# Attention scores and row maxima as 32-row TensorE tiles

## The diff under test

The 96 matmuls of the ST steps and those MX matmuls that handle a single head (stage 0 and stages 4 to 7, 40 matmuls) take only the 32 rows of their head from both operands, and are placed as a tile of 32 rows by 128 columns at these rows. The MX matmuls of several heads in stages 1 to 3 stay as they are. `kz` is still cleared and filled as before, and the order of steps stays. The line numbers of the profile are those of the kernel before: L1689 is the MX matmul, L1715 the ST matmul, L1732 the PV matmul.

```diff
                         if half == 0 and g < DIRECT:
                             for head in heads:
                                 pe.wait_ge(*kz_done(g, head))
+                        if len(heads) == 1:
+                            rows = slice(R * heads[0], R * heads[0] + R)
+                            last = t.matmul(bank_of(step)[:, at:at + w], q1[rows, g, i * P:(i + 1) * P], kz[rows, g, heads[0], 0:w],
+                                            start=True, stop=True, tile_position=(R * heads[0], 0))
+                            continue
                         last = t.matmul(bank_of(step)[:, at:at + len(heads) * w].rearrange("p (h k) -> p h k", k=w),
                                         q1[:, g, i * P:(i + 1) * P], kz[:, g, heads[0]:heads[-1] + 1, 0:w], start=True, stop=True)
                     last.then_inc(mx_filled, 1)
...
                     for j, i, tiles, at in units(half)[u]:
                         first = (i - 2 * half) * P
-                        last = t.matmul(st_ps[:, n % 2, at:at + tiles * P], kz[:, g, h, j * P:(j + 1) * P],
-                                        q2[:, s % 2, first:first + tiles * P], start=True, stop=True)
+                        rows = slice(R * h, R * h + R)
+                        last = t.matmul(st_ps[:, n % 2, at:at + tiles * P], kz[rows, g, h, j * P:(j + 1) * P],
+                                        q2[rows, s % 2, first:first + tiles * P], start=True, stop=True, tile_position=(R * h, 0))
                     last.then_inc(st_filled, 1)
```

## The program it belongs to

```python
# x: (8, 512, 128); 16 heads of 8; causal; f32
y = layernorm(layernorm(x), ln_w, ln_b)
q, k, v = einsum('bsd,hde->bhse', y, wq | wk | wv)
scores = einsum('bhse,bhte->bhst', q, k) / sqrt(8) + causal
attn = einsum('bhst,bhte->bshe', softmax(scores), v)
x = x + attn.reshape(..., 128) @ wo + layernorm(x)
# mixture of 8 experts (128 -> 512 -> 128), top 2 by gate, all experts computed
gate = layernorm(x) @ W_gate
mask = softmax(gate where gate >= second largest, else -inf)
h = relu(layernorm(x) @ W1 + b1)
x = x + ((h @ W2 + b2) * mask).mean(experts)
```

## Where the time went without the edit

| | |
|---|---|
| time, median of 3 runs | 112.25 us (111.72 to 112.29) |
| profiled execution | 112.44 us; span of its slowest core 110.7 us |
| TensorE matmuls | busy 105.3 us (95%), 852 instructions |
| TensorE weight loads | busy 92.2 us (83%), 852 |
| VectorE | busy 91.8 us (83%), 302 |
| GpSimd | busy 89.9 us (81%), 117 |
| ScalarE | busy 78.0 us (70%), 187 |
| chain that ended last | TensorE 70%, DMA 12%, GpSimd 7% |
| granted TensorE clock, slowest core | 1.000 |

### One profiled run, no edit

The page is one execution under the profiler, slowest core; times in us unless marked ns, Lnnn a source line. Parts: engine busy times, 40 slices in busy tenths (PEclk is TensorE's granted clock), DMA queues, the critical chain, the costliest instruction groups (busy, mean ns, idle before and its releaser), DMA issues.

```text
span 110.7 us, 2787 instructions; the slowest of 8 cores (109.0 to 110.7 us)
## 1 busy us (share of the span) xinstructions
PE 105.3 (95%) x852; PEld 92.2 (83%) x852; DVE 91.8 (83%) x302; ACT 78.0 (70%) x187; POOL 89.9 (81%) x117
## 2 busy tenths in 40 slices
PE   4999999999999999999999997999999999999991
PEld 4998788888978786768977997999999988988890
DVE  5857959898989998795899698899998967788881
ACT  0516588898799984899786695886988789948100
POOL 6595968999946499977797977599999989969940
DMA  3695021011546340671230147100026000000003
GB/s 64 123 243 147 0 56 36 12 36 36 131 141 162 84 89 4 181 145 55 95 90 14 34 121 294 30 0 3 6 87 289 8 0 0 0 6 0 0 0 95
DMA packets 9053, 8.07 MB, mean 73 GB/s; under 512 B 1304, under 2 KB 7504, under 8 KB 9040
## 3 DMA queue, kind: packets, MB, share of 16 engines
q1 hardware_dynamic: 8320, 7.58, 24.6%
q10 hardware_dynamic: 720, 0.33, 1.4%
HBM read 6.84 MB, written 0.28 MB: 64 GB/s over the span
## 4 chain that ended last, share of the span: by engine, by line
PE 70%; DMA 12%; POOL 7%; SPq 3%; issue 2%; DVE 2%; ACT 2%; DVEq 0%; POOLq 0%
PE st_ps L1627 7%; PE st_ps L1715 6%; DMA junk<-masks 6%; PE pv_ps L1732 5%; PE shared L1783 5%; DMA w_raw<-in_w_dram 5%; PE shared L1689 5%; PE shared L1785 4%; PE shared L1784 4%; PE pv_ps L1804 3%; PE st_ps L1804 3%; PE pv_ps L1802 3%; PE pv_ps L1801 3%; PE st_ps L1801 3%; PE st_ps L1802 3%
## 5 line engine op out<-in xcount | busy, mean ns | idle before, releaser
L1475 DVE CUSTOM_DVE_ANT_0 junk<-shared,mask 128x384 f32<-128x384 f32 (+2 forms) x64 | 28.2, 486 | 3.7 <-PE shared L1689 2.5
L1332 ACT ACTIVATE p<-st_ps 128x384 f32<-128x384 f32 (+1 forms) x48 | 24.1, 528 | 5.0 <-PE st_ps L1715 4.6
L1245 POOL TENSOR_TENSOR w_lo<-w_raw,w_hi 128x512 fp32r<-128x512 f32 x16 | 21.0, 1319 | 2.3 <-ACT w_hi L1344 1.5
L1239 POOL TENSOR_SCALAR_AFFINE_SELECT p<-p 128x256 f32<-128x256 f32 x32 | 13.3, 433 | 6.5 <-ACT p L1332 6.5
L1689 PE MATMUL shared<-kz,q 128*128 128x512 f32 (+3 forms) x49 | 18.1, 402 | 0.1
L1715 PE MATMUL st_ps<-q,kz 128*128 128x256 f32 x96 | 18.1, 281 | 0.0
L1715 PEld LDWEIGHTS st_ps<-q,kz 128*128 128x128 f32 x96 | 15.4, 189 | 2.7 <-ACT p L1332 1.1
L1132 POOL TENSOR_TENSOR kz<-p,kz 128x256 fp32r<-128x256 f32 (+1 forms) x15 | 14.1, 961 | 1.0 <-ACT p L1377 1.0
L1783 PE MATMUL shared<-x,w_lo 128*128 128x256 f32 (+1 forms) x44 | 13.7, 312 | 0.0
L1132 POOL TENSOR_TENSOR kz<-early,kz 128x256 fp32r<-128x256 f32 x15 | 12.1, 819 | 1.4 <-DVE early L1568 1.2
L1784 PE MATMUL shared<-x,w_hi 128*128 128x256 f32 (+1 forms) x44 | 13.0, 295 | 0.0
(11 more groups left out here) (160 smaller groups left out, 301.2 us busy)
## 6 DMA issues: line engine op xcount, KB each, us to landing
w_raw<-in_w_dram SPq DMA_DIRECT2D x16, 256.0 KB, 4.2
p<-masks SPq DMA_DIRECT2D x2, 768.0 KB, 7.5
kz<-x SPq DMA_DIRECT2D x24, 32.0 KB, 1.9
junk<-masks SPq DMA_DIRECT2D x2, 256.0 KB, 6.0
wqkv_s<-in_wqkv_dram ACTq DMA_DIRECT2D x1, 192.0 KB, 4.2
early<-in_x_dram SPq DMA_DIRECT2D x1, 128.0 KB, 4.2
out_dram<-xr SPq DMA_DIRECT2D x1, 128.0 KB, 1.9
early<-in_x_dram ACTq DMA_DIRECT2D x1, 64.0 KB, 3.0
```

Source lines behind the costliest of these rows:

```text
L1239: g.affine_select(out=v, in_=v, compare_op=ALU.is_ge, fill=0.0, base=0, pattern=[[0, 2], [1, P]], channel_multiplier=-1).then_inc(p_masked, 1)
L1245: g.tensor_tensor(w_lo[:, n, part], w_raw[:, step[1] % WRAW, :], w_hi[:, n, part].bitcast(F32), ALU.subtract).then_inc(w_lo_ready, 1)
L1332: a.activation(p[:, s % 2, h, 4 * u:4 * u + w // P, :].rearrange("p b q -> p (b q)"), st_ps[:, n % 2, 0:w], ACT.Exp, scale=scale).then_inc ...
L1475: last = v.tensor_tensor_reduce(out=junk[:, n % 2, part], in0=bank_of(step)[:, part], in1=mask[:, S - w:S], op0=ALU.add, op1=ALU.min, scal ...
```

## On the chip

The edit cost 23.0% of the run time.

The changed kernel takes 139.22 us (median of 4 runs, 137.83 to 140.05) against 112.27 us. The loss is 27 us. The ratio is 1.230, with a 95% interval of 1.224 to 1.237, if only fast runs are compared, in which both dies take about as long (here 137.83 and 138.43 us); the kernel before has slow ones too, two of 122.84 and 123.95 us beside the later runs, with clocks of 0.83 to 0.92 on the four cores of one die. The forecast was slower, 116.7 us, with a range of 110.5 to 121 us.

The account below looks back on a forecast made before the run. The prediction took TensorE to set the pace between about 16 and 58 us. Added changes of 11 us less 4 us of overlap left 7 us, 4.5 us reaching the end: 116.7 us, 8 times in 10 between 110.5 and 121 us.

Parts of the forecast that it names:

- the price of the tiles themselves: Score and maxima matmuls: time follows moving columns, 0.24 us per 512 score columns with 128 or 32 rows, so nothing saved.
- The reshaping: Between whole-array work and tiles: TensorE seems to run empty, 0.17 us a change, 65 added changes, 11 us.
- The net sum: Over the span: 11 us of changes less 4 us back, net 7 us, some hidden before 42 us, 4.5 us reaching the end.
- overlap: Within runs of tiles: some 35 neighbours at different heads could run side by side, 0.11 us each, 4 us back.

## Review

### Why the prediction was wrong

**The main cause was not in it.** The forecast priced the tiles at the clock of the kernel before, 1.00. With the change, the granted clock falls to 0.50, the lower of the two levels (1.2 GHz), on all eight cores, somewhere between 31 and 38 us, and comes back between 80 and 88 us; on the slowest core the last tiled score step starts at 82.5 us and the clock rises between 86 and 87 us. On two cores it also falls for some 3.5 us behind the first maxima tiles, and rises again while whole-array matmuls run. Of the 27 us that the change costs (112.27 to 139.22), 18.7 come back when only the number of rows is doubled: the same tiles with 64 rows in place of 32 took 120.5 us, with the clock at 1.00 on most cores. So the number of rows in the tiles decides here. It is not 32 rows as such: with tiles in only the second matmul of each score step, 8,192 columns instead of 36,352, the clock stayed at 1.00. The strongest evidence that the clock is the time is one execution of the kernel in which only the score matmuls were tiles: core 3 kept 1.000 and took 119.3 us, core 4 fell to 0.809 and took 143.2 us, with the same instructions.

**The step that failed** was the price of the tiles themselves. The forecast let 512 columns of scores take 0.24 us whether 128 rows or 32 hold data, so that the change by itself would cost nothing and only reshaping, the changes of the array between whole and tiles, could. At the same clock that holds: on a core that kept 1.00 with the score matmuls alone as tiles, matmuls of 256 columns in one run of tiles start 0.118 us apart, as two of them did on the whole array before (0.12 us). But in the changed kernel the clock didn't stay the same: the median score matmul went from 281 to 410 ns, and TensorE got through 5.5 matmul records per us at clock 0.50, where it did 7.4 at 1.00. That TensorE was busy was no protection: it was recorded busy for 50.00 of 50 us at clock 0.50. The Trainium skill (TensorE: Matmul & The Clock Gate, What's actually happening) says that the gate is set by how busy the engine has been of late. The two levels that the Trainium skill has there are the two seen here. By the recorded busy time, 50.00 of 50 us, it would have been the upper one; the measured 0.50 decides.

**The reshaping was right in kind and size.** The forecast read 0.17 us for each change between whole array and tiles from the PV steps, and counted 65 added changes; the order of the matmuls in the trace has 63. With tiles in the second matmul of each score step only, the clock stayed at 1.00 and 87 added changes cost 13.3 us, 0.15 us each. The Trainium skill (TensorEngine Tiling (Array Packing), Key Properties) says that a change of tiling mode drains TensorE. This run agrees with those 0.15 us.

**The net sum was low even where the clock held.** The forecast let 4.5 us of reshaping less overlap reach the end. No core of the changed kernel kept the clock, so its own sum was not measured; three others come near. With 64-row tiles, the cores that kept the clock had spans of 114.4 to 116.3 us, some 5.5 us above the 109.0 to 110.7 us of before. With 32-row tiles on cores that kept it, spans were some 9 us above (118.0 to 119.3 us) with the score matmuls alone as tiles, and some 7.5 us above (117.4 us, one core) with the maxima matmuls alone. How much of the difference between 63 times 0.15 us and 5.5 us is overlap and how much was hidden was not separated. Overlap itself is there: in the changed kernel, while its clock is full, a maxima matmul, two score matmuls and another maxima matmul of other heads start within 0.02 us.

**The range was too narrow above.** Its upper end, 121 us, is 8.7 us above the kernel before, less than the 11 us that the forecast itself counted for reshaping with nothing hidden and nothing overlapping. A fall of the clock, for which the profile before held no row, had no place in it.

**What falls and what stays open.** Reshaping as the reason for the low clock is ruled out by the run with 87 added changes at 1.00. Tiles that run side by side are not the reason, either: with the maxima matmuls alone as tiles hardly any did (one of ten pairs of neighbouring tiles), and the clock still fell on 15 of 16 cores in two executions. That the loss grows in proportion to the tiled columns is ruled out as well: with the score matmuls alone as tiles the kernel took 144.95 us, with the maxima matmuls alone 140.06 us, each a loss as large as that of both together. Putting 20,480 columns of whole-array work between the score tiles brought the clock back to 1.00 and the time from 144.95 to 135.02 us, but the same addition in the kernel with both kinds of tiles left the clock at half and took 173.0 us. Where the line runs between the two is open, and why some cores of one execution keep the clock is, too.

### What to carry to other kernels

A tile of a quarter of the array's rows takes as many columns as the whole array does, and a kernel in which such tiles make up much of TensorE's work can lose half of its clock; operands padded with zeros to all 128 rows kept it in the profiled execution here (0.997 or more on all cores). Small tiles have to earn more by running side by side than the 0.15 us that each change between whole array and tiles cost, so they want long runs of different tiles. When a change touches the shape of matmuls on a TensorE that sets the pace, look at the granted clock of every core first, and give the forecast a case in which it falls.

### What the runs showed of the hardware that was not expected

- The granted clock was 0.50 for 50 us in which TensorE had no idle time in the records; what had gone before was 32-row tiles for most of the score and maxima work.
- In one execution, cores with the same program kept 1.000 (119.3 us) or fell to 0.809 (143.2 us).
- Adding whole-array matmuls whose result is overwritten made a kernel 10 us faster (144.95 to 135.02 us), since the clock stayed at 1.00.
- Tiles of 64 rows kept the clock on most cores, with a short fall (mean 0.971) on at least one core of each execution.
